# GpSimd's second diagonal operand of the next group, placed behind VectorE's gate product

**Profile.** How to read it: one execution, slowest core, us unless ns; L and a number is a source line. 1 busy time by engine, 2 the same in 40 slices (tenths; PEclk the granted TensorE clock), 3 DMA queues, 4 the chain that set the end, 5 groups by cost and what they waited for, 6 DMA issues and landing times.

```text
span 718.2 us, 11921 instructions
## 1 busy us (share of the span) xinstructions
PE 640.4 (89%) x3756; PEld 531.3 (74%) x3756; DVE 542.0 (75%) x1430; ACT 317.9 (44%) x577; POOL 297.4 (41%) x213
## 2 busy tenths in 40 slices
PE   0578999999998989889898998979798999999998
PEld 0566888988887866666575766656687889889887
DVE  3999869779887358687877969786789767596662
ACT  3453533524433534655555565553452524435222
POOL 4255472555623532323423332332035644643542
PEclk9999999999998998999999999998999999999999
DMA  9102000000000000000000000000000000000000
GB/s 341 68 1 68 0 1 1 0 0 0 2 1 1 1 0 1 1 1 2 0 0 0 0 0 0 0 0 1 1 0 1 2 30 0 0 29 0 29 0 30
DMA packets 6964, 11.06 MB, mean 15 GB/s; under 512 B 1041, under 2 KB 5905, under 8 KB 6545
## 3 DMA queue, kind: packets, MB, share of 16 engines
q1 hardware_dynamic: 6928, 10.63, 4.1%
HBM read 8.53 MB, written 2.10 MB: 15 GB/s over the span
## 4 chain that ended last, share of the span: by engine, by line
PE 54%; DVE 24%; issue 13%; ACT 5%; POOL 2%; SPq 1%; DVEq 1%; ACTq 0%; POOLq 0%
PE bank L1418 35%; PE bank L1564 16%; PE bank L1424 4%; DVE work L802 3%; DVE work L844 1%; DVE x L874 1%; DVE work L597 1%; DVE equal L573 1%; DVE rs L431 1%; DVE equal L581 1%; DVE work L479 1%; DVE work L585 1%; DVE rs L427 1%; DVE equal L570 1%; ACT work L1174 1%
## 5 line engine op out<-in xcount | busy, mean ns | idle before, releaser
L1290 POOL TENSOR_TENSOR workr<-work,workr 128x512 fp32r<-128x512 f32 x64 | 100.4, 1569 | 173.0 <-ACT workr L990 173.0
L1418 PE MATMUL bank<-workr,wg 128*128 (+1 forms) x384 | 101.6, 400 | 3.2 <-DVE work L597 3.2
L1564 PEld LDWEIGHTS bank<-wd,workr 128*128 128x128 f32 x768 | 99.9, 191 | 5.4 <-POOL workr L1290 0.8
L1564 PE MATMUL bank<-wd,workr 128*128 128x256 f32 x768 | 102.8, 283 | 0.0
L1418 PE MATMUL bank<-workr,wu 128*128 (+1 forms) x384 | 98.9, 393 | 0.0
L1424 PE MATMUL bank<-cst,work 128*128 128x128 f32 (+1 forms) x368 | 58.6, 284 | 43.5 <-DVE work L479 25.2
L990 ACT ACTIVATE workr<-work 128x512 fp32r<-128x512 f32 x64 | 40.4, 631 | 110.0 <-DVE work L597 56.5
L1424 PEld LDWEIGHTS bank<-cst,work 128*128 128x128 f32 (+1 forms) x368 | 43.4, 146 | 61.7 <-issue 40.3
L1418 PEld LDWEIGHTS bank<-workr,wu 128*128 128x128 f32 x384 | 73.4, 191 | 15.9
L1418 PEld LDWEIGHTS bank<-workr,wg 128*128 128x128 f32 x384 | 69.8, 193 | 15.7 <-DVE work L597 3.7
L597 DVE SCALAR_TENSOR_TENSOR work<-work,bank 128x512 f32<-128x512 f32 x64 | 43.7, 683 | 49.6 <-PE bank L1418 23.6
(11 more groups left out here) (151 smaller groups left out, 1172.9 us busy)
## 6 DMA issues: line engine op xcount, KB each, us to landing
x<-in_u SPq DMA_DIRECT2D x4, 512.0 KB, 6.8
out<-x SPq DMA_DIRECT2D x3, 512.0 KB, 3.0
work<-in_wu SPq DMA_DIRECT2D x1, 1024.0 KB, 5.9
work<-in_wg SPq DMA_DIRECT2D x1, 1024.0 KB, 8.0
work<-in_wd SPq DMA_DIRECT2D x1, 1024.0 KB, 11.8
work<-in_win SPq DMA_DIRECT2D x1, 640.0 KB, 3.6
work<-in_de SPq DMA_DIRECT2D x1, 512.0 KB, 10.6
work<-in_ue SPq DMA_DIRECT2D x1, 512.0 KB, 11.4
```

What stands on the lines that cost most here:

```text
L1290: gp.tensor_tensor(gus[:, LO, n % 2, :], gu[:, n % 2, :], gus[:, HI, n % 2, :].bitcast(fp32), ALU.subtract)\
L1418: last = nc.tensor.matmul(out, lhsT, rhs, start=n == 0, stop=n == len(pairs) - 1)
L1564: last = nc.tensor.matmul(o, lhsT, rhs, start=u % NU == 0 and m == 0 and g % 2 == 0, stop=u == NU - 1 and m == 2, skip_group_check=True)
```

**Old kernel.**

- time, median of 3 (lowest to highest): 715.59 us (712.74 to 715.64)
- profiled execution: its own time: 720.03 us
- its span in the trace: 718.2 us
- TensorE busy: 640.4 us, 89%
- VectorE busy: 542.0 us, 75%
- ScalarE busy: 317.9 us, 44%
- GpSimd busy: 297.4 us, 41%

**Computes.**

```python
xBC = silu(conv(zxbcdt[..., 512:1152], taps=4)); z = zxbcdt[..., :512]
Lmat = exp(segsum(A * dt))                    # decay between two tokens of a chunk
Y_diag = einsum('bhcls,bcshp->bhclp', CB * Lmat, X * dt)
Y = Y_diag + Y_off + D * x                    # Y_off: from the state of earlier chunks
y = rmsnorm(Y * silu(z)) @ W_out.T
```

**Patch.** Before GpSimd makes the second tile's `adiag` of the next group, it now also waits until VectorE's gate product (L847, semaphore `yg`) of this group's second tile is done. The first tile's `adiag` is made when it was. Where the helper is called for the first tile alone, ahead of the scan, nothing changes.

```diff
                 pool.wait_ge(S["a"], nth(b + 1))
                 for g in tiles:
                     pool.wait_ge(S["segps"], nth(2 * (b * AG + g - 1)))
+                    if g == 1:
+                        pool.wait_ge(S["yg"], nth(b * AG))
                     gp.tensor_tensor(adiag[g][:, :].rearrange("p (h l) -> p h l", h=NH),
                                      tri_incl.unsqueeze(1).to_broadcast([P, NH, P]),
                                      a[:, q, g, :].unsqueeze(2).to_broadcast([P, NH, P]), ALU.mult).then_inc(S["ad"], 1)
```

**Predicted.** The prediction took the chain through VectorE and ScalarE at a scan group's end, with TensorE waiting, as the bound. About 1.0 us per loop group, six groups 6 us: 715.6 - 6 = 709.6 us, range 707.0 to 713.0.

**Effect.** The kernel now needs 0.86% less time.

| | before | after |
|---|---|---|
| time, median of 6 runs each | 715.53 us | 709.47 us |
| lowest to highest | 712.74 to 719.77 us | 708.24 to 712.22 us |
| ratio after / before | | 0.9914 (95% interval 0.9889 to 0.9938) |
| profiled execution: its own time, span | 720.03, 718.2 us | 709.49, 707.7 us |
| VectorE busy | 542.0 us | 530.9 us |

The kernel is 6.1 us faster (0.86% by the ratio). The gate product answers as follows to the earlier trace rows; the view is again the line's instructions, duration min/median/max in ns.

A forecast was written before the change was run, and what follows sets the result against it.

The forecast's parts named there:

- the gain per group: In the scan loop, each group was to gain about 1.0 us, six groups 6 us.
- The product was read as standing still while GpSimd works: At a group's end, VectorE's gate product, all operands in SBUF, stands still during GpSimd's operands: 2.41 us, 0.69 at its fastest.
- Not all of the 1.7 us: Gate product ends near 410.5 instead of 412.2; ScalarE, busy until 411.36, takes the squares only 0.9 us earlier.
- The transposes that wait for the convolution: TensorE's next transposes, idle 1.03 us for ScalarE's last SiLU, follow it; a loop group gains about 1.0 us.
- VectorE's six convolution products behind the gate product: At a group's end, they can start near 411.1 instead of 412.15 and end 1.0 us earlier.
- The first group gains nothing: In the first scan group the transposes already start with no idle time, so the change gains nothing there.
- The moved operand costs nothing: Behind the gate product, the moved operand runs beside products from PSUM, which are not held, and is ready long before TensorE wants it.
- the way named to a slower end: Moved operand holds the convolution products: 1.9 us traded for 1.7 us per group, about 717 us; slower by over 0.5%: 0.04.

**Why the prediction was right.**

The prediction was 709.6 us, faster by 6 us; measured were 709.47 us and 6.1 us. That the total came within 0.2 us is in part luck, as single times of either kernel lie 4 to 7 us apart; the firmer hit is the gain per group, forecast as 1.0 us and measured as 1.02 us.

- **Main cause.** At the end of each of the loop's six groups GpSimd's second 128x1024 operand, which it reads from SBUF for 1.9 us, held VectorE's gate product, whose two inputs were both in SBUF: 2.41 us instead of 0.69 us. With the operand behind the product a group takes 30.67 us instead of 31.70 us, and six groups make 6.1 us. It was shown from three sides. With the operand made at its old place too, and again behind the product, the product took 2.41 us and the kernel 716.33 us (ratio to the kernel before 0.9995, 0.9972 to 1.0018). With a fill of 1.80 us at the old place, which reads nothing, the product took 0.69 us, also where the fill began first, and a group 30.67 us. With the old order, but one of the product's inputs in PSUM, it took 0.69 us, a group 30.56 us and the kernel 710.61 us (0.9911).
- **The product was read as standing still while GpSimd works, for having its operands in SBUF.** Right, and the fill narrows it: work of GpSimd that only writes did not hold it. The Trainium skill says in its page SBUF - State Buffer, section Who interferes with whom, that a VectorE instruction with two SBUF inputs takes its second one through a read interface that it shares with GpSimd. The runs show who is held (2.41 against 0.69 us) and agree; the interface itself no run shows.
- **Not all of the 1.7 us that the product was to end earlier arrives at TensorE.** Right. The transposes that wait for the convolution were forecast 1.0 us earlier and came 1.06 us earlier. VectorE then waited 0.57 us for ScalarE to write the input of the next convolution block, which it had not done before.
- **VectorE's six convolution products behind the gate product were forecast to start near 411.1 instead of 412.15 in the group shown.** Right. They started 3.15 us after the group's first operand did (408.35 - 405.20); counted from the old start, 407.93, that is 411.08.
- **The first group gains nothing, as TensorE does not wait there.** Right: from its first operand to the next group's, 312.87 - 279.46 = 33.41 us before and 312.99 - 279.52 = 33.47 us after. The product was held there too (2.31 us before, 0.69 us after), but behind it VectorE sat idle for 1.39 us before, until ScalarE had the next input ready, so the hold cost nothing.
- **The moved operand costs nothing beside products that read PSUM.** Right: six of them, the first half beside it, took 2.95 us as they did without it, and the kernel with the second operand left out took 709.47 us and 30.67 us a group. So the way named to a slower end, the moved operand holding these products for 717 us, did not open.

**What to carry to other kernels.**

A VectorE row far above its own minimum (here 2.41 against 0.69 us), ending just behind a GpSimd row, was here a wait that the profile books as busy time; no row shows it as idle. Look whether both of its inputs lie in SBUF and GpSimd reads SBUF at that time: then move the GpSimd work off it, or leave one input in PSUM, which here gained the same. Count only what the engines behind it can use: of 1.7 us, 1.0 us arrived, since the next input was not there earlier.

**What had not been expected of the hardware.**

The hold goes both ways, and in the two places shown the one that starts first keeps its time. In the changed kernel GpSimd's product on the state (L1390, 1.04 us alone) meets the gate product of a group's first tile. Two places of its timeline:

```profile
305.65 1.03 POOL L1390 TENSOR_TENSOR state<-state,work 64x512 f32<-64x512 f32 x1 [3.85 <-PE bank L1420]
...
398.17 1.43 POOL L1390 TENSOR_TENSOR state<-state,work 64x512 f32<-64x512 f32 x1 [3.99 <-PE bank L1420]
```

```profile
305.70 1.54 DVE L847 TENSOR_TENSOR work<-work 128x512 f32<-128x512 f32 x1
...
398.00 0.69 DVE L847 TENSOR_TENSOR work<-work 128x512 f32<-128x512 f32 x1
```

At 305 GpSimd is 0.05 us ahead, keeps its 1.03 us, and VectorE takes 1.54 us. At 398 VectorE is 0.17 us ahead, keeps its 0.69 us, and GpSimd takes 1.43 us.

And TensorE's clock falls in some profiled executions at the scan's ends and not in others: 0.78 of full speed in a stretch of the last group in the kernel before and 1.00 in the kernel after, 0.66 in the first group of both and 1.00 there with the fill. In the kernel before, TensorE had been busy for 6.58 of the 10 us from 475 to 485 us, at a clock of 1.00, before the fall in the last group. The last group alone set the two spans 3.2 us further apart, beside a change of 6 us. From 312 to 470 us the clock was 1.00 in all six traces, so the time per group was the surer measure. What decides the clock in a given execution was not tried.
